# Where the first values' matmuls of an attention unit stand in TensorE's queue

**Profile.** One profiled execution on the slowest core, in us unless ns is written; L12 is line 12 of the kernel. 1 busy time (PEld: TensorE's weight loads), 2 busy tenths in 40 slices (PEclk: granted clock), 3 DMA queues, 4 the chain that ended last, 5 costly groups with the idle time before them and its releaser, 6 DMA issues.

```text
span 2069.9 us, 42570 instructions; the slowest of 8 cores (2058.9 to 2069.9 us)
## 1 busy us (share of the span) xinstructions
PE 1838.1 (89%) x16089; PEld 866.2 (42%) x16196; DVE 1115.4 (54%) x1725; ACT 1422.4 (69%) x1495; POOL 126.9 (6%) x109
## 2 busy tenths in 40 slices
PE   3645688588999999999999999999999999999999
PEld 2212344244444444444444444444444444444444
DVE  6446776474435654565446445555456545444572
ACT  6447788477687777777777777777767777776231
POOL 0420112010000100010001000000001000000000
PEclk9777899699999999999999999999999999999999
DMA  9499776653233232412243323432333223212332
GB/s 292 141 296 335 261 247 196 194 179 77 42 77 108 83 59 70 99 66 57 47 96 90 98 47 72 113 93 47 77 108 85 59 67 62 52 47 67 86 69 70
DMA packets 236455, 229.49 MB, mean 111 GB/s; under 512 B 204384, under 2 KB 204640, under 8 KB 228192
## 3 DMA queue, kind: packets, MB, share of 16 engines
q1 hardware_dynamic: 236256, 226.76, 40.1%
HBM read 139.70 MB, written 36.70 MB: 85 GB/s over the span
## 4 chain that ended last, share of the span: by engine, by line
PE 64%; ACT 11%; DVE 9%; issue 9%; DMA 4%; POOL 1%; SPq 0%; DVEq 0%; ACTq 0%; POOLq 0%
PE PA L940 16%; PE PA L954 12%; PE PS L833 10%; PE PV L849 9%; ACT P L997 5%; PE PA L905 5%; PE PA L927 4%; DMA X<-x 2%; PE PS L954 2%; ACT H L1005 2%; ACT L983 2%; PE PS L940 2%; PE PA L875 2%; DVE s_tmp L1334 1%; DMA H<-w1t 1%
## 5 line engine op out<-in xcount | busy, mean ns | idle before, releaser
L997 ACT ACTIVATE P<-PS,s_nbnd 128x1024 bf16<-128x1024 f32 x1024 | 1078.6, 1113 | 370.4 <-PE PS L833 369.0
L940 PE MATMUL PA<-W,YB 128*128 128x512 fp8e4 x1808 | 460.9, 382 | 0.2 <-DVE H L1322 0.2
L954 PE MATMUL PA<-W,HT 128*128 128x512 fp8e4 x1792 | 436.6, 380 | 0.0
L833 PE MATMUL PS<-QB,K 64*128 64x512 bf16 x2048 | 338.9, 392 | 80.5 <-ACT P L997 77.2
L849 PEld LDWEIGHTS PV<-V,P 128*128 128x128 bf16 x8192 | 322.0, 99 | 145.6 <-issue 42.5
L849 PE MATMUL PV<-V,P 128*128 128x65 bf16 x8192 | 342.0, 196 | 17.3 <-DVE AO L1163 16.8
L1322 DVE TENSOR_SCALAR H<-PA,s_c 128x512 f32<-128x512 f32 x216 | 161.6, 750 | 301.7 <-PE PA L940 301.6
L954 PEld LDWEIGHTS PA<-W,HT 128*128 128x128 bf16 x1792 | 153.6, 98 | 198.4 <-issue 54.7
L940 PEld LDWEIGHTS PA<-W,YB 128*128 128x128 bf16 x1808 | 147.9, 98 | 200.8 <-issue 80.3
L833 PEld LDWEIGHTS PS<-QB,K 64*128 64x128 bf16 x2048 | 72.2, 94 | 305.9 <-issue 300.9
L1136 POOL TENSOR_TENSOR XQ<-XS 128x1024 f32<-128x1024 f32 x32 | 69.3, 2166 | 1206.0 <-DVE XS L1253 1206.0
(11 more groups left out here) (135 smaller groups left out, 1264.6 us busy)
## 6 DMA issues: line engine op xcount, KB each, us to landing
X<-x SPq DMA_DIRECT2D x56, 512.0 KB, 5.4
W<-w1t SPq DMA_DIRECT2D x18, 1024.0 KB, 12.8
W<-w2t SPq DMA_DIRECT2D x16, 1024.0 KB, 16.1
y<-X SPq DMA_DIRECT2D x32, 512.0 KB, 2.8
WR<-scr_wo SPq DMA_DIRECT2D x7, 2048.0 KB, 8.5
WR<-scr_wq SPq DMA_DIRECT2D x6, 2048.0 KB, 10.9
H<-w1t SPq DMA_DIRECT2D x8, 1024.0 KB, 16.4
scr_ao<-AO SPq DMA_DIRECT2D x8, 1024.0 KB, 7.1
```

The costliest lines, as they stand in the source:

```text
L833: ins = q.matmul(out=PS[:, i % 2, 512 * r:512 * r + 512], lhsT=K[64 * r:64 * r + 64, s, pr, 128 * kt:128 * kt + 128], rhs=QBc[p % 2][64 * ...
L940: ins = q.matmul(out=o, lhsT=YT[:, c], rhs=W1[:, c, 512 * n:512 * n + 512], start=(c == 0), stop=(c == 7))
L954: ins = q.matmul(out=o, lhsT=HTc[T >= DIRECT and T % 2][:, c], rhs=W2[:, c, 512 * h:512 * h + 512], start=(c == 0), stop=(c == 31))
L997: q.activation(out=P[:, i % 4], in_=PS[:, i % 2], func=AF.Exp, bias=nbnd[:, 0:1], scale=0.125).then_inc(sems["EXP"], 1)
```

**Old kernel.**

| what | value |
|---|---|
| time, median of 3 runs | 2067.97 us (2067.57 to 2220.45) |
| profiled execution, its own time | 2071.44 us |
| its span, slowest core (core 4) | 2069.9 us |
| spans of the eight cores | 2058.9 to 2069.9 us |
| mean granted TensorE clock, core 4 | 0.959 |
| busy: TensorE, ScalarE, VectorE, GpSimd | 1838.1, 1422.4, 1115.4, 126.9 us |
| idle of TensorE before scores, for exponentials | 77.2 us |

**Reference program.**

```python
xn = layernorm(layernorm(x)) ; q = layernorm_64(xn @ Wq) ; k, v = split(xn @ Wkv) ; k = layernorm_64(k)
attn = softmax(q @ k.T / 8)                 # 16 heads of 64, 2048 x 2048 each
x = x + (attn @ v) @ Wout
h = gelu(quant_act(layernorm(x)) @ quant_weight(w1).T)      # 1024 -> 4096
x = x + quant_act(h) @ quant_weight(w2).T                   # 4096 -> 1024
```

**Patch.** In the steps with `k % 8 == 1`, `mid` becomes `granted`, so that the first of the two loops over jobs takes all jobs of the step and the second, behind PV, finds none. All other steps are as they were. In the last stage there are neither scores nor PV in these steps.

```diff
             granted += base + (bonus if gelu and 0 < p < NB else 0.0)
-            mid = spent if p and k == 0 else (spent + granted) / 2
+            mid = spent if p and k == 0 else granted if k % 8 == 1 else (spent + granted) / 2
             last = k == 63
```

**Estimate beforehand.** TensorE was taken as the limit from about 400 us; savings of 5 x 0.9 + 2 x 0.9 + 0.8, about 7 us, less a part reappearing at the exponentials, gave 6 us less: 2062 us, range 2056 to 2068.

**Outcome.** The edit hardly moved the run time (-0.39%).

The changed kernel took 2063.68 us, median of 22 runs (lowest 2058.03); the kernel before, run beside it, 2068.54 us (lowest 2065.9). The ratio is 0.9961, with a 95% interval of 0.9945 to 0.9978: 8.1 us less, between 4.5 and 11.4. (The medians hold some executions in which a die ran at a lower clock; the ratio leaves them out, so it is the figure to use.) The profiled execution took 2062.70 us with a span of 2061.1 us on core 2; the granted clock of its cores was 0.960 to 0.966, against 0.959 to 0.966 before, so over the whole span the clock does not tell the two apart.

A forecast was written before the change was run, and what follows sets the result against it.

The forecast's parts named there:

- the sum of 6 us: Whole kernel: 5 x 0.9 + 2 x 0.9 + 0.8, about 7 us, of which part reappears; 6 us less expected.
- the five waits of 1.30 us: Five of ten unit boundaries where TensorE waits for VectorE's normalisation: one group pulled ahead saves some 0.9 of 1.30 us each.
- TensorE's busy row: From about 400 us on it stands at nine tenths, so TensorE is the limit and matmuls pace each step.
- the early gaps: Where TensorE also waits for exponentials, 77.2 us in all, mostly before 400 us; part of the saving there reappears.
- The long waits: Waits of 3.27 us and, early on, 5.6 us for the normalisation: each loses one group's time, about 0.9 us, not more.
- the small waits: Three waits of TensorE for the normalisation, 0.4 to 0.6 us: two might vanish, 0.8 us in the sum.
- the ceiling: TensorE's wait for the normalisation, 16.8 us at only ten of 64 boundaries: the change can save at most that, 0.8%.
- Only the wait for the normalisation can be removed: At the 64 reordered steps the change can take away only TensorE's wait for VectorE's normalisation of the unit before, 16.8 us.
- The way to end slower: The group pulled ahead needs a bank copied behind the normalisation: 0.75 us at all 64 units would cost 48 us, about 2116.

**Why the prediction came out right, and where its sum was off.**

The main cause of the 8.1 us: TensorE waits less, at the start of a unit's values, for VectorE to normalise the unit before. With a group of other matmuls pulled into that gap, the wait that the profile lists on the slowest core fell from 16.8 to 7.5 us, and the boundaries of this kind from the second stage on shortened by 6.0 us together (by the interval from one unit's normalisation to the next, median of the cores; units are counted from 0, eight to a stage). When the normalisation was made to read a constant tile, so that there was no such wait, the old order had the same gains at the same boundaries (and more where the wait was longest), and the new order added nothing to them. A second cause is worth 1.5 us: at three boundaries the matmuls pulled ahead ended the output projection earlier, and a chain over three engines hung on that. The rest, 0.6 us, is not resolved: it would lie in units 1 to 8, which vary by more than that. The forecast was 6 us less, 2062 us; the ratio of 0.9961 is 8.1 us, the median 2063.68 us, and the interval of 4.5 to 11.4 us holds both. The mechanism was the one forecast; the sum of 6 us was made of terms of the wrong size, which partly cancelled (4.5 us forecast for the five waits of 1.30 us against 2.7; nothing forecast for the 1.8 us of short waits and the 1.5 us of the projection), so that it came so near is in part luck. One reading was early: TensorE's busy row stands at nine tenths from about 517 us on, not 400 (at eight from 414).

- *Five waits of 1.30 us would give 0.9 us each.* They gave 0.55 each. At the boundary itself the forecast held: the step shortened by 0.86 us (4.32 to 3.46). But 0.31 us came back in the next step, before its scores, as the exponentials had begun late: on ScalarE they stood behind the reciprocal root of the feed-forward norm. With the wait removed altogether the five still gave 0.55 each; with the root moved behind the exponentials the change gave 0.87. This is the step that failed: it priced the gap at TensorE alone and did not ask which wait ends last once the gap is closed. The forecast did expect a part to come back at the exponentials, but only in the early gaps, as it took most of TensorE's 77.2 us of waiting for exponentials to lie before 400 us. Only 36.3 us of it do, and all five givebacks came later.
- *The long waits give one group's time, 0.9 us.* Right at unit 14 (3.27 us waited, 0.89 gained in the median). With the wait removed wholly that unit gained 4.33 us, so the gain was limited by the work that could be pulled ahead. That 4.33 us exceeds the wait has a second part, which the forecast left out: on all eight cores before, the granted clock stood at half (1.2 of 2.4 GHz) for 3.4 or 6.8 us from about the end of the wait on, and without the wait on none. In the changed kernel, with 2.4 us of the wait left, six cores show the stretch and take 22.4 to 22.7 us for the unit; the two that do not take 21.02. For the longest, 5.6 us early on, the trace gives no clear figure, as the medians of units 1 to 8 vary by up to 1.1 us.
- *Of the small waits, two might vanish.* One, of 0.47 us, did, and brought 0.62 us; another, of 0.37 us, stands at half (0.18) in the list of the core profiled after; the third, of 0.60 us at unit 7, stayed as it was, for there no job stood behind the values that could have gone ahead.
- *16.8 us at ten boundaries is the ceiling.* The gain stayed below it, but not all of it came from there. With the change at only those ten boundaries, the intervals from unit 9 on shortened by 4.3 us instead of 7.6; with the change at the 54 others alone, by 3.3 us. Nine further boundaries held a wait for the normalisation, 0.28 us at four and 0.13 to 0.15 at five, 1.8 us together, which the list of waits doesn't hold, because the modelled end of the matmuls covers it. The Trainium skill, "Perfetto Trace Analysis", section "Tensor Engine Instruction (MATMUL, LD_WEIGHTS)", says that a matmul's end in the profile is an estimate from its size and a memory delay and not an observation. The trace agrees: a group shown as 1.04 us long is followed after 0.87 us where nothing holds the next one up.
- *Only the wait for the normalisation can be removed.* Wrong by the 1.5 us of units 58, 60 and 62, 0.49 us each. There the matmuls pulled ahead were the last of the output projection; its row norm on VectorE, the root on ScalarE, the exponentials queued behind the root and the scores that wait for those all moved 0.49 us forward. With the root placed behind the exponentials all three units fell from 24.50 to 22.72 us, and the one with the change was no shorter than the two without it. The Trainium skill, "TensorE: Matmul & The Clock Gate", in the table at its head, gives ScalarE a strict first-in-first-out queue; the trace agrees, as exponentials whose scores began at 1750.46 us, and which in the two steps before had followed such scores after 0.55 us, began at 1753.05, behind a root that had waited for VectorE until 1752.4.
- *The way to end slower: a group pulled ahead waits for its bank.* It occurs, but is small: six listed waits of at most 0.33 us, 1.8 us in all, against 0.2 us before (from start to start the one at unit 26 is 0.50 us).

**What to carry to other kernels.**

Work pulled into a wait of TensorE was worth the shorter of the wait and the work here (0.62 us where the wait was the shorter, a group's 0.87 where the work was), and then only what the next wait left of it: follow the trace one or two steps on, to the engine that is now last. A list of waits on TensorE misses those shorter than the modelled tail of the matmuls before them, 0.17 us in this case, and shows the others too short by it; compare the start-to-start time of the same pair where nothing holds it up. A small instruction that waits on another engine, here a root of half a microsecond (two instructions, 0.29 and 0.20 us), delayed all that stood behind it in its queue: moving it behind the exponentials shortened three units by 1.78 us each, where the change gave them 0.49.

**What the runs showed that was not expected.**

From the third stage on most intervals repeat to about 0.02 us from core to core and from execution to execution: unit 17 took 26.04 to 26.05 us on all eight cores before and 25.42 to 25.43 after. (Not all: unit 26 took 22.34 to 22.36 us on five cores after, and up to 23.88 on the other three, where TensorE waited up to 1.5 us for a transfer into QB, which its matmuls of line 905 read. The kernel before has no such wait from 500 us on; whether the change brings it or chance stays open. So the median of the cores is what was compared.) Single boundaries can thus be compared at hundredths of a microsecond, while the time of the whole kernel, with three rounds, left intervals of 2 to 4 us either way. And the two halves of the change added up: from unit 9 on, 4.28 and 3.27 us apart, 7.56 together.
